# Running sum in rounded halves, and an expert router taken in shorter steps between attention slots

### What does this kernel compute?

```python
# token stage: signature increments, summed over positions
def step(levels, v):
    ...
    return (tuple(new), sig)
_, sigs = jax.lax.scan(step, init, dx)
h = sigs @ W.T + b
...
# relative attention, 32 batches of 256 positions, 8 heads of 16
attn1 = jnp.einsum('bhqd,bhkd->bhqk', rq, rk)
attn2 = jnp.einsum('bhqd,qkd->bhqk', rq, rk2)
attn = jax.nn.softmax((attn1 + attn2) * (1.0 / math.sqrt(c)), axis=-1)
w1 = jnp.einsum('bhqk,bhkd->bhqd', attn, rv)
w2 = jnp.einsum('bhqk,qkd->bhqd', attn, rv2)
h = h + (w1 + w2) @ Wo + bo
...
# router of the expert stage, on the layer norm xf of h
scores = jax.nn.sigmoid(xf @ gate_w.T)
top_scores, top_idx = jax.lax.top_k(scores, 2)
top_scores = top_scores / (top_scores.sum(-1, keepdims=True) + 1e-20) * 2.5
flat_e = top_idx.reshape(-1)
oh = jax.nn.one_hot(flat_e, 64, dtype=jnp.int32)
pos = jnp.take_along_axis(jnp.cumsum(oh, axis=0), flat_e[:, None], axis=1)[:, 0] - 1
buf = jnp.zeros((64, 256, d)).at[flat_e, pos].set(x_pairs, mode='drop')
```

### Which lines change?

In the token stage, `inc` is rounded on ScalarE into an FP32R half, VectorE makes the remainder, and the running sum is four FP32R matmuls (two of 256 columns for both tiles, two of 128) in place of three float32 ones of 128 columns. In the relative attention the router's lags become 2, 3, 4 and 5 in place of 3, 4, 6 and 7. Turning a unit's rows and multiplying them with the gate are two steps: the turn in slot 3, the logits in slot 1 of the next unit, read by VectorE directly from PSUM. Count and weigh move to slot 1, places and scores to slot 2, and the second choice to slot 3. The small sums of the scores move from GpSimd to VectorE. GpSimd makes the places of a chunk first, then the factors of the unit, then the scatters. The remainder of the queries' first head pair is taken in slot 3 and the other three in the next slot 0; the normalisation of x is taken three units ahead, in slot 2. The wait for the position queries moves from the content scores to the position scores.

```diff
+        inc_p = [m.sb(f"inc_{k}", [P, 2, D], FP32R) for k in "hl"]
+        upto_r = m.sb("upto_r", [P, T], FP32R)
...
-                        dve.wait_ge(h_ready, b)
+                        dve.wait_ge(inc_round, b)
...
+                def increment_remainder(b):
+                    dve.wait_ge(inc_round, b + 1)
+                    rest(nc.vector, inc_p[1][:], inc[:], inc_p[0][:]).then_inc(inc_rest, 1)
...
                     feat_remainder(b, 1)
+                    increment_remainder(b - 1)
                     total(b + 1, 0)
...
+                def increments(b):
+
+                    act.wait_ge(inc_ready, 2 * b + 2)
+                    if not isinstance(b, int) or b >= 1:
+                        act.wait_ge(h_ready, b)
+                    nc.scalar.activation(inc_p[0][:], inc[:], ACT.Copy).then_inc(inc_round, 1)
...
-                    pe.wait_ge(inc_ready, 2 * b + 2)
+                    pe.wait_ge(inc_rest, b + 1)
                     if not first:
                         pe.wait_ge(h_done, b)
-                    nc.tensor.matmul(h_ps[:, 0, :], upto[:, 0:P], inc[:, 0, :], start=True, stop=True)
-                    nc.tensor.matmul(h_ps[:, 1, :], upto[:, P:T], inc[:, 0, :], start=True, stop=False)
-                    nc.tensor.matmul(h_ps[:, 1, :], upto[:, 0:P], inc[:, 1, :], start=False,
-                                     stop=True).then_inc(h_ready, 1)
+                    both = h_ps.rearrange("p s d -> p (s d)")
+                    for k in range(2):
+                        nc.tensor.matmul(both, upto_r[:, 0:P], inc_p[k][:].rearrange("p s d -> p (s d)"), start=(k == 0),
+                                         stop=False)
+                    for k in range(2):
+                        last = nc.tensor.matmul(h_ps[:, 1, :], upto_r[:, P:T], inc_p[k][:, 0, :], start=False,
+                                                stop=(k == 1))
+                    last.then_inc(h_ready, 1)
...
-LAG_X, LAG_TOP, LAG_COUNT, LAG_PLACE = 3, 4, 6, 7
+LAG_X, LAG_TOP, LAG_CHOOSE, LAG_COUNT = 2, 3, 4, 5
...
-        turned1 = [m.sb(f"turned1_{j}", [P, T + 2 * E1N]) for j in range(2)]
+        turned1 = [m.sb(f"turned1_{j}", [P, T]) for j in range(2)]
...
-        to_turn, logit_ps = t_flat[:, 1, 0:T], t_flat[:, 1, T:T + 2 * E1N].rearrange("p (t e) -> p t e", t=2)
-        count_ps = t_flat[:, 1, 0:CT1 * E1N].rearrange("p (t e) -> p t e", t=CT1)
-        (stats_ready, gp, rstd_ready, rows_ready, routed, route_read, top_ready, odds_ready, vec, both_ready, count_done,
-         work_ready, place_ready, before_ready, share_ready, one_ready,
-         sig_ready, sums_ready, over_ready) = (m.sem(n) for n in (
-             "stats_ready gp rstd_ready rows_ready routed route_read top_ready odds_ready vec both_ready count_done "
-             "work_ready place_ready before_ready share_ready one_ready "
-             "sig_ready sums_ready over_ready").split())
+        to_turn, logit_ps = t_flat[:, 1, 0:T], t_flat[:, 1, 0:2 * E1N].rearrange("p (t e) -> p t e", t=2)
+        count_ps = t_flat[:, 1, T:T + CT1 * E1N].rearrange("p (t e) -> p t e", t=CT1)
...
-                        pe.wait_ge(qp_ready, b + 1)
...
+                    if u == 0:
+                        pe.wait_ge(qp_ready, b + 1)
...
-                    if u == 2 and b >= LAG_X:
-                        pe.wait_ge(route_read, b - LAG_X + 1)
-                    if u == 0 and chunk_at(b - 1, LAG_COUNT) is not None:
-                        pe.wait_ge(work_ready, chunk_at(b - 1, LAG_COUNT) + 1)
+                    if u == 0 and b > LAG_X:
+                        pe.wait_ge(route_read, b - LAG_X)
+                    if u == 2 and b >= LAG_TOP:
+                        pe.wait_ge(top_ready, b - LAG_TOP + 1)
+                    if u == 2 and chunk_at(b, LAG_COUNT) is not None:
+                        pe.wait_ge(work_ready, chunk_at(b, LAG_COUNT) + 1)
...
-                def route_rows(b):
-
-                    if b < B:
-                        pe.wait_ge(rows_ready, b + 1)
+                def turn_x1(b):
+
+                    pe.wait_ge(rows_ready, b + 1)
                     if b >= 1:
-                        pe.wait_ge(route_read, b)
-                    if b < B:
-                        for t in range(2):
-                            last = nc.tensor.transpose(to_turn[:, t * P:(t + 1) * P],
-                                                       x1[b // RB % NX1][:, 2 * (b % RB) + t, 0, 0:D], ident[:])
-                    if b >= 1:
-                        for t in range(2):
-                            last = nc.tensor.matmul(logit_ps[:, t, :], turned1[(b - 1) % 2][:, t * P:(t + 1) * P],
-                                                    gate_sb[:], start=True, stop=True, skip_group_check=True)
-                    last.then_inc(routed, 1)
+                        pe.wait_ge(top_ready, b)
+                    if b + LAG_X >= LAG_COUNT:
+                        pe.wait_ge(work_ready, (b + LAG_X - LAG_COUNT) // RB + 1)
+                    for t in range(2):
+                        last = nc.tensor.transpose(to_turn[:, t * P:(t + 1) * P],
+                                                   x1[b // RB % NX1][:, 2 * (b % RB) + t, 0, 0:D], ident[:])
+                    last.then_inc(rows_turned, 1)
+
+                def logits(b):
+
+                    pe.wait_ge(route_read, b + 1)
+                    for t in range(2):
+                        last = nc.tensor.matmul(logit_ps[:, t, :], turned1[b % 2][:, t * P:(t + 1) * P],
+                                                gate_sb[:], start=True, stop=True, skip_group_check=True)
+                    last.then_inc(logit_done, 1)
...
-                    if u == 1 and LAG_X <= bb <= B + LAG_X:
-                        if bb > B and chunk_at(bb - 1, LAG_COUNT) is not None:
-                            pe.wait_ge(work_ready, chunk_at(bb - 1, LAG_COUNT) + 1)
-                        route_rows(bb - LAG_X)
-                    if u == 3 and chunk_at(bb, LAG_COUNT) is not None:
-                        if bb >= B:
-                            pe.wait_ge(route_read, min(bb - LAG_X, B) + 1)
-                        count(chunk_at(bb, LAG_COUNT))
+                    if u == 1:
+                        if chunk_at(bb, LAG_COUNT) is not None:
+                            pe.wait_ge(route_read, min(bb - LAG_X, B))
+                            count(chunk_at(bb, LAG_COUNT))
+                        if LAG_TOP <= bb < B + LAG_TOP:
+                            logits(bb - LAG_TOP)
+                    if u == 3 and LAG_X <= bb < B + LAG_X:
+                        turn_x1(bb - LAG_X)
...
-                    if u == 1 and have(b + 2):
-                        project_k(b + 2)
+                    if u == 1:
+                        pe.wait_ge(eT_v, NU * b + u + 1)
+                        route(b, u)
+                        if have(b + 2):
+                            project_k(b + 2)
...
-                    if u % 2 == 1:
+                    if u == 3:
...
-                def read_route(b):
-
-                    act.wait_ge(routed, b + 1)
+                def read_turned(b):
+
+                    act.wait_ge(rows_turned, b + 1)
                     if b >= 2:
                         act.wait_ge(xt_out[b % 2], 16 * (b // 2))
-                    if b >= 3:
-                        act.wait_ge(top_ready, b - 2)
-                    lo, hi = (0 if b < B else T), (T + 2 * E1N if b else T)
-                    nc.scalar.activation(turned1[b % 2][:, lo:hi], t_flat[:, 1, lo:hi], ACT.Copy).then_inc(route_read, 1)
+                    nc.scalar.activation(turned1[b % 2][:], to_turn, ACT.Copy).then_inc(route_read, 1)
...
-                    if u == 0 and LAG_X <= bb < B + LAG_X:
+                    if u == 1 and LAG_X <= bb < B + LAG_X:
                         rows(bb - LAG_X)
                     if u == 0 and chunk_at(bb, LAG_COUNT) is not None:
                         read_odds(chunk_at(bb, LAG_COUNT))
-                    if u == 1 and LAG_X <= bb <= B + LAG_X:
-                        read_route(bb - LAG_X)
+                    if u == 3 and LAG_X <= bb < B + LAG_X:
+                        read_turned(bb - LAG_X)
...
-                def add_one(q):
-
-                    pool.wait_ge(odds_ready, q + 1)
-                    if q >= 1:
-                        pool.wait_ge(sig_ready, q)
-                    nc.gpsimd.tensor_scalar(one_more[:], odds[q % 2][:], 1.0, None, ALU.add).then_inc(one_ready, 1)
-
-                def sum_scores(q):
-
-                    pool.wait_ge(sig_ready, q + 1)
-                    link(nc.gpsimd.tensor_tensor(sums[:], sig[:, 0], sig[:, 1], ALU.add))
-                    nc.gpsimd.tensor_scalar(sums[:], sums[:], 1e-20, None, ALU.add).then_inc(sums_ready, 1)
...
-                    q = chunk_at(b, LAG_COUNT - 1)
+                    q = chunk_at(b, LAG_CHOOSE)
                     if q is not None:
-                        add_one(q)
+                        locate(q)
```

(110 more changed lines are left out.)

### What did one profiled run look like?

One profiled execution on the slowest core, in us unless ns is written; L12 is line 12 of the kernel. 1 busy time (PEld: TensorE's weight loads), 2 busy tenths in 40 slices (PEclk: granted clock), 3 DMA queues, 4 the chain that ended last, 5 costly groups with the idle time before them and its releaser, 6 DMA issues. The chain is left out here.

```text
span 2158.0 us, 59101 instructions
## 1 busy us (share of the span) xinstructions
PE 1747.0 (81%) x21991; PEld 1432.7 (66%) x21991; DVE 1411.1 (65%) x3365; ACT 926.8 (43%) x2288; POOL 848.8 (39%) x1748
## 2 busy tenths in 40 slices
PE   5999999999789739943999999999998996066660
PEld 4888888888577639942887777777777775033440
DVE  6777777777578746655677777777777775123334
ACT  2111111111376407732677666666666663022220
POOL 3333333333016556631012433434444445655551
PEclk9999999999899859975999999999999998588875
DMA  8900000000300012230233333333333332064427
GB/s 309 103 0 0 0 0 0 0 0 0 135 28 26 26 52 70 72 107 25 53 62 71 69 66 67 71 67 70 72 74 76 71 69 45 33 191 123 125 66 242
DMA packets 312522, 147.59 MB, mean 68 GB/s; under 512 B 205094, under 2 KB 291140, under 8 KB 311876
## 3 DMA queue, kind: packets, MB, share of 16 engines
q1 hardware_dynamic: 299732, 118.38, 23.8%
q0 software_dynamic: 12544, 25.91, 3.7%
HBM read 72.03 MB, written 73.37 MB: 67 GB/s over the span
## 5 line engine op out<-in xcount | busy, mean ns | idle before, releaser
L1808 ACT ACTIVATE rel_e<-rel_s_ps,rel_neg_max 128x255 f32<-128x255 f32 x512 | 199.9, 476 | 68.9 <-DVE rel_neg_max L2082 68.4
L495 PE MATMUL tok_main_ps<-tok_w_h,tok_feat_h 128*128 128x512 f32 x512 | 205.6, 402 | 0.9 <-DVE tok_feat_low L99 0.9
L495 PE MATMUL tok_main_ps<-tok_w_h,tok_feat_l 128*128 128x512 f32 x512 | 200.1, 391 | 0.0
L495 PE MATMUL tok_main_ps<-tok_w_l,tok_feat_h 128*128 128x512 f32 x512 | 199.7, 390 | 0.0
L2082 DVE TENSOR_REDUCE rel_neg_max<-rel_s_ps 128x4 f32<-128x1020 f32 x128 | 155.4, 1215 | 51.6 <-PE rel_s_ps L1597 50.0
L2053 DVE SCALAR_TENSOR_TENSOR rel_q_head_l<-rel_qT,all_k_mask,rel_q_head_h 32x256 fp32r<-32x256 f32 x256 | 112.3, 475 | 94.3 <-ACT rel_q_head_h L1799 92.0
L1616 PEld LDWEIGHTS rel_t_ps<-all_k_ident,rel_e 128*128 128x128 f32 x1024 | 110.6, 142 | 83.6 <-issue 80.0
L1616 PE MATMUL rel_t_ps<-all_k_ident,rel_e 128*128 128x128 f32 x1024 | 140.1, 280 | 29.4 <-DVE rel_work L2171 16.2
L84 POOL TENSOR_TENSOR tok_q_pre<-tok_v_q,tok_v 128x128 f32 (+1 forms) x32 | 39.2, 1225 | 312.3 <-DVE tok_q L269 298.0
L1583 PE MATMUL rel_s_ps<-rel_k_h,rel_q_head_h 128*128 128x256 f32 x512 | 155.9, 304 | 4.8 <-DVE rel_q_pos L2063 4.8
L296 DVE TENSOR_REDUCE tok_inc<-tok_prod 128x128 f32<-128x1024 f32 x64 | 128.8, 2012 | 34.9 <-PE tok_small_ps L511 33.8
(11 more groups left out here) (333 smaller groups left out, 4737.0 us busy)
## 6 DMA issues: line engine op xcount, KB each, us to landing
rel_q_rep<-q_rows SPq DMA_DIRECT2D x256, 64.0 KB
o_rows<-rel_rv SPq DMA_DIRECT2D x256, 64.0 KB
x_slots<-early_zeros SPq DMA_DIRECT2D x16, 520.0 KB, 6.5
exp_x<-x_slots SPq DMA_DIRECT2D x32, 260.0 KB, 2.9
y_rows<-early_zeros SPq DMA_DIRECT2D x16, 512.0 KB, 6.5
final_y<-y_rows SPq DMA_DIRECT2D x16, 512.0 KB, 10.1
exp_x<-x_slots SPq DMA_DIRECT2D x72, 65.0 KB, 1.8
rows_y<-y_rows SPq DMA_DIRECT2D x8, 512.0 KB, 6.5
```

The source lines that it names most:

```text
L495: nc.tensor.matmul(main_ps[s][:, cols], feat[fk][:, s, j, :], w_p[wk][:, j, cols], start=(j == 0 and (fk, wk) == (0, 0)), stop=False)
L1808: last = nc.scalar.activation(e[u % 2][:, n, 0:L], s_ps[u % 2][:, n, 0:L], ACT.Exp, bias=neg_max[u % 2][:, n:n + 1])
```

### How long did it take before?

| | before |
|---|---|
| median of the timed runs | 2156.07 us |
| profiled execution, its own time | 2159.81 us |
| span of its profile | 2158.0 us |
| TensorE busy | 1747.0 us (81%) |
| VectorE busy | 1411.1 us (65%) |
| ScalarE busy | 926.8 us (43%) |
| GpSimd busy | 848.8 us (39%) |

### What did the forecast say?

TensorE was taken to bound the token stage and the relative attention, GpSimd the end of the latter. 2156 - 8 (token stage) - 28 (loop) - 18 (tail) = 2102 us, range 2080 to 2132.

### Did it help?

Change in run time: -2.4%.

The kernel with the change takes 2108.46 us (median of four runs, 2105.31 to 2111.61), the kernel before 2157.01 us beside it. The ratio is 0.9764, with a 95% interval of 0.9742 to 0.9787. The profiled execution took 2111.48 us, its span is 2109.7 us.

The account below looks back on a forecast made before the run.

Parts of the forecast that it names:

- The two larger terms: Relative attention loop, 28 us less, and the stretch to the last scatter behind it, 18 us less.
- The step on the loop: Relative attention: spreading router work ends TensorE's waits for work tile and eT copy; 42 us, counted as 28 after new waits.
- overloaded fourth slot: Relative attention: accumulate, choose_first, scores and weigh on top of VectorE's attention work delay TensorE; about 2.6 us per router step.
- the new waits: Relative attention: heavier second slot, eT awaited ahead of key projection, turned rows at slot zero; they reduce 42 us to 28.
- the way to the other side: Relative attention: VectorE's second slot delays eT and scores about 1.5 us per unit; loop loses 48 us, 2178 us; slower 0.05.
- The tail: End of relative attention, GpSimd as the chain: less work behind the last factors, 18 us less before the expert stage.
- freeing the factors: End of relative attention, GpSimd: factors no longer start behind an older chunk's places and eight scatters; 11.6 us.
- one chunk's places: End of relative attention, GpSimd: estimated 4 us for the places of one chunk, part of the 18 us.
- The token stage: TensorE-bound stage: cheaper running sum saves 8 us over 32 batches; added rounding and remainder fit idle time on ScalarE and VectorE.
- the term of 0.25 us per batch: Token stage, TensorE: running sum 0.40 to 0.45 us instead of 0.58, and a shorter first product; about 0.25 us less.

### Why the prediction came out right in the sum, and where its steps failed

**The time.** 2102 us was forecast and 2108.46 us measured, against 2157.01 us before. The two larger terms were nearly of the right size, but the causes given for both were wrong, so that the sum came this close is in good part luck.

**The main cause.** Most of the gain comes from when VectorE takes the remainders of the rounded queries. Before, it wanted the remainder of a head pair in the very slot in which ScalarE rounds that pair, and stood 56.1 us of 500 in that wait, up to 1.7 us at a time. Everything behind in VectorE's program was late with it: the weighing of the router, the maxima, the copy of the turned exponentials (eT), and then TensorE, which sets the pace. With only the remainders moved to slots 3 and 0 and the normalisation of x to slot 2, the kernel before went from 2159.39 to 2122.28 us and its loop (first to last exponential of the relative attention) from 782.7 to 746.6 us. With the remainders alone put back, the kernel after went from 2108.46 to 2132.77 us and its loop from 759.9 to 785.3 us. The Trainium skill says, in "Trainium Architecture — The Big Picture", section "Inside one NeuronCore", that each engine runs an instruction stream of its own in parallel and meets the others only through semaphores; the trace agrees: in one slot of the kernel before VectorE waited 0.82 us for a rounding, and TensorE then 1.58 us for the eT copy behind it.

**The step on the loop failed in its cause.** The prediction put TensorE's two waits, for the router's work tile and for the eT copy, down to an overloaded fourth slot with accumulate, choose_first, scores and weigh. That slot does not exist: scores and weigh fall in even units, accumulate and choose_first in odd ones. Both waits (13.4 and 13.6 us of 500) vanished in the kernel in which only the remainders and the normalisation of x were moved and the router was left as it was. I had read who TensorE waited for and not asked what VectorE had been waiting for. The size, 28 us forecast and 22.8 measured, is the difference of two terms that I had not seen as such: 36.1 us from the two moves on VectorE, of which the remainders are the larger part, and 13.3 us lost again with the new router.

**What was given back was named.** Among the new waits the prediction listed the eT copy awaited ahead of the key projection. That one is real: TensorE stood 0.9 us there in every unit. With the key projection put back ahead of that wait the loop takes 747.3 us in place of 759.9 and the kernel 2092.86 us in place of 2108.46, so this one line costs the change 12.6 us, nearly all of the 13.3 that were lost again. The feared overload of VectorE in slot 1 (48 us in the way to the other side) did not come: in that kernel the new router's VectorE work is all in place.

**The tail: right size, wrong reason.** From the last exponential to the last scatter 18 us were forecast to go, of which 11.6 for freeing the factors (of the layer norm ahead of the router) from behind the scatters; 22.5 went (77.5 to 55.0 us), and 0.8 of it with the order: with scatters ahead of factors again the tail was 55.8 us. In the kernel after GpSimd has next to no gap there, and two pieces of work swapped on an engine that is never idle leave its end where it was. What counts is what is left. The two timelines can be compared piece by piece: behind the last exponential GpSimd had four chunks of places and scatters before and has three now, 14.4 us less; the waits for VectorE between the chunks, 4.9 us, are gone, and so are GpSimd's small sums, 2.4 us; the rest, 0.8 us, is the wait for the first places and the factors. The missing chunk is the work of the shorter lags, and its 14.4 us are most of what the forecast had put down to the order (11.6 us) and to one chunk's places (4 us): its count of the work was sound. The waits go with the small sums, which now are VectorE's: before, VectorE waited up to 13.4 us for one of them, and GpSimd then for VectorE's places. No run shows these sums moved alone. With all places and scatters made one chunk later, which is where the kernel before had them, only 7.8 us of the tail came back: one chunk, 14 us, less the 7 us by which GpSimd is behind in the kernel after when the last statistics come.

**The order matters elsewhere.** The same swap, scatters ahead of factors, made the loop 10.6 us longer: every second unit's factors came 10 us late, ScalarE's rows waited for them (7.9 us of 500), and TensorE for ScalarE (4.0 us of 500). The prediction gave the order no share in the loop.

**The token stage.** The mechanism held; 8 us were forecast. With this part alone the stage took 6.8 us less (521.0 us in place of 527.8), and the whole kernel 5.2 us less, with an interval of 3.9 to 8.6 that doesn't exclude the forecast. The step that was a little off is the term of 0.25 us per batch: the timelines show 0.17 us for the running sum, within its estimate, and 0.04 us for the product behind it, where about 0.1 was counted; 6.7 us in 32 batches. The added rounding and remainder cost nothing that can be seen, as forecast. The Trainium skill's page "FP8 and Floating Point Precision", section "TensorE Precision Notes", says that true FP32 takes four passes through the array; the trace goes with it: from one float32 product of 128 columns to the next it is 0.22 us, about the 0.23 us of an FP32R product of four times as many columns. Against an FP32R product of 128 columns, 0.07 us, it is three times.

### What carries over to other kernels?

When the bounding engine waits for another engine's result, look next at that other engine's own list of waits ahead of the result; the cause can be an instruction further up in its program that waits for something else, and moving that one a slot later can be worth more than thinning out the work behind it. In a tail where one engine never idles, count the work that is left rather than its order. When a wait is moved forward in the bounding engine's program, keep independent work ahead of it: here 0.4 us of it was worth 12.6 us over 32 units.

### What was not expected?

VectorE stood in two waits per unit, together under 3 us (56.1 us in 500 us, about 20 units). Taking them away, with the normalisation of x moved beside it, shortened the loop by 36.1 us, 1.1 us per unit, though VectorE was busy for only 305 of 400 us in that stretch (1200 to 1600 us). And 0.4 us less of waiting per unit in TensorE's list (9.2 + 8.9 us down to 5.2 + 4.5 us over 20 and 21 waits) shortened the loop by 12.6 us, 0.39 us per unit: in this loop TensorE's idle time is paid in full.
